# Two stages of a graph and expert kernel run as one pipeline, with part of the layer 2 outputs kept in HBM

**Trace summary.** One profiled execution on the slowest core, in us unless ns is written; L12 is line 12 of the kernel. 1 busy time (PEld: TensorE's weight loads), 2 busy tenths in 40 slices (PEclk: granted clock), 3 DMA queues, 4 the chain that ended last, 5 costly groups with the idle time before them and its releaser, 6 DMA issues.

```text
span 2497.7 us, 31847 instructions
## 1 busy us (share of the span) xinstructions
PE 2464.2 (99%) x11166; PEld 2001.2 (80%) x11166; DVE 1729.5 (69%) x2170; ACT 1156.9 (46%) x1695; POOL 326.7 (13%) x354
## 2 busy tenths in 40 slices
PE   8999999999999999999999999999999999999998
PEld 6666668888888888888888888888888888888887
DVE  6999976666666666666666666666666666666665
ACT  5767754444444444444444444444444444444443
POOL 5777640000000000000000000000000000000000
PEclk9888989999999999999999999999999999999999
DMA  3433410000000000000000000000000000000000
GB/s 109 135 118 122 138 44 18 5 14 17 17 17 17 17 17 17 17 17 17 17 17 8 8 17 17 17 17 17 17 17 17 17 17 17 17 17 4 13 17 17
DMA packets 50621, 74.19 MB, mean 30 GB/s; under 512 B 2930, under 2 KB 42402, under 8 KB 50594
## 3 DMA queue, kind: packets, MB, share of 16 engines
q1 hardware_dynamic: 50290, 73.57, 8.8%
q10 hardware_dynamic: 304, 0.27, 0.0%
HBM read 40.28 MB, written 33.55 MB: 30 GB/s over the span
## 4 chain that ended last, share of the span: by engine, by line
PE 87%; DVE 1%; issue 1%; POOL 1%; ACT 0%; POOLq 0%; ACTq 0%; DVEq 0%
PE bank L933 28%; PE bank L926 28%; PE bank L928 28%; PE bank L919 1%; PE bank L861 1%; PE bank L874 0%; POOL rstd L403 0%; PE bank L910 0%; DVE bn L649 0%; ACT x_buf L545 0%; DVE t_buf L686 0%; DVE t_buf L674 0%; ACT t_buf L490 0%; PE bank L982 0%; POOL var_eps L400 0%
## 5 line engine op out<-in xcount | busy, mean ns | idle before, releaser
L573 ACT ACTIVATE z<-bank,bn_shift,bn_scale 128x512 f32<-128x512 f32 x1024 | 799.2, 781 | 1063.3 <-PE bank L933 1036.3
L762 DVE TENSOR_TENSOR z<-z,w_bcast 128x1024 f32<-128x1024 f32 x256 | 313.6, 1225 | 177.1 <-ACT z L573 177.1
L752 DVE CAST h1h<-z 128x1024 fp32r<-128x1024 f32 x256 | 179.0, 699 | 322.5 <-ACT z L573 322.5
L926 PE MATMUL bank<-h1h,w_hi 128*128 128x512 f32 x1024 | 399.0, 390 | 2.4 <-DVE h1h L752 2.4
L926 PE MATMUL bank<-h2h,w_hi 128*128 128x512 f32 x1024 | 398.5, 389 | 0.9 <-DVE h2h L767 0.9
L928 PE MATMUL bank<-h1h,w_lo 128*128 128x512 f32 x1024 | 398.8, 389 | 0.0
L928 PE MATMUL bank<-h2h,w_lo 128*128 128x512 f32 x1024 | 398.4, 389 | 0.0
L769 DVE TENSOR_TENSOR h2l<-z,h2h 128x1024 fp32r<-128x1024 f32 x256 | 378.3, 1478 | 8.7
L754 DVE TENSOR_TENSOR h1l<-z,h1h 128x1024 fp32r<-128x1024 f32 x256 | 314.7, 1229 | 8.8
L933 PE MATMUL bank<-h1l,w_hi 128*128 128x512 f32 x1024 | 316.3, 390 | 1.0 <-DVE h1l L754 1.0
L933 PE MATMUL bank<-h2l,w_hi 128*128 128x512 f32 x1024 | 315.6, 389 | 0.1
(11 more groups left out here) (124 smaller groups left out, 2783.2 us busy)
## 6 DMA issues: line engine op xcount, KB each, us to landing
x_ring<-in_x_dram SPq DMA_DIRECT2D x32, 512.0 KB, 4.5
x_scratch<-x_buf SPq DMA_DIRECT2D x32, 512.0 KB, 3.1
x_even<-x_scratch SPq DMA_DIRECT2D x16, 512.0 KB, 3.2
x_odd<-x_scratch SPq DMA_DIRECT2D x16, 512.0 KB, 3.3
out_dram<-x_even SPq DMA_DIRECT2D x16, 512.0 KB, 3.0
out_dram<-x_odd SPq DMA_DIRECT2D x16, 512.0 KB, 3.0
w_raw<-in_L_ffn_W_dram SPq DMA_DIRECT2D x16, 256.0 KB, 4.5
w_raw<-in_L_ffn_Wo_dram SPq DMA_DIRECT2D x8, 256.0 KB, 4.7
```

The costliest lines, as they stand in the source:

```text
L573: nc.scalar.activation(z[:, c * R:(c + 1) * R], bank[:, 2 * layer + c, :], ACT.Relu, bias=bn_shift[:, layer, i:i + 1], scale=bn_scale[:, l ...
L752: nc.vector.tensor_copy(h1h[:, e % 2], z1[:]).then_inc(s_h1h, 1)
L762: nc.vector.tensor_tensor(z, z, w_bcast[:, e:e + 1, :].to_broadcast([P, KC * Q, N]), ALU.mult).then_inc(s_z2w, 1)
L926: nc.tensor.matmul(dst, w_at(w_hi, n, e, c, h), hi[:, rows], start=(first and c == 0), stop=False)
```

**Old kernel.**

| what | value |
|---|---|
| time, median of 3 | 2498.47 us (2491.35 to 2500.14) |
| span of the profiled execution | 2497.7 us |
| PE (TensorE) busy | 2464.2 us, 99% |
| DVE (VectorE) busy | 1729.5 us, 69% |
| ACT (ScalarE) busy | 1156.9 us, 46% |
| POOL (GpSimd) busy | 326.7 us, 13% |
| DVE 128x1024 `x1_buf` (line 704), 60 to 340 us, mean of 29 | 2545 ns |
| POOL 128x1024 `acc` (line 428), 60 to 340 us, mean of 28 | 2365 ns |

**Reference program.**

```python
# graph layer, h = layernorm(x)
h_in  = einsum('mn,bnd->bmd', origin * adj, h)
h_out = einsum('mn,bnd->bmd', origin.T * adj, h)
x = x + relu((h_in + edge_bias) * sigmoid(h @ gate_weight + bias_gate)
           + (h_out + out_edge_bias) * sigmoid(h @ out_gate_weight + out_bias_gate)
           + h * sigmoid(h @ loop_gate))
# experts, f = layernorm(x)
w = softmax(mean(f, axis=0) @ Wr + br)                  # (nodes, 8): needs every batch row
h = relu(bn1(einsum('bfd,edh->bfeh', f, W1) + b1))
h = relu(bn2(einsum('bfeh,ehk->bfek', h, W2) + b2))
y = einsum('bfeh,ehd->bfed', h, Wo) + bo
x = x + einsum('bfed,fe->bfd', y, w)
```

**Change tried.** The two stages become three parts. The graph layer's quads now run in slots; from the third slot on, each slot also holds four units (tile, expert) of layers 1 and 2, so that 15 tiles pass these layers while the graph layer runs. Their layer 2 outputs, before the multiplication with `w`, go to HBM (120 blocks of 128x1024). The other 17 tiles then run all three layers, and 15 of them take in, at each expert, also the layer 3 of one spilled tile. Layer 1 and layer 2 share a PSUM bank in that part, to make room for the second pair of layer 3 sums. The normalized `x2` is stored to HBM and loaded back in place of being computed again. The gate logits are computed on VectorE, and TensorE's transposes and small matmuls for them are gone. The low part of layer 1's output is computed on GpSimd. Between the parts shown, the diff is cut.

```diff
+    LAG = 2
+    NS = (NQ - LAG) // 2
+    U0 = NS * E
+    NF = NQ - NS
...
+        def slots(eng, slot):
+            for s in range(-2, RING):
+                slot(s // RING, s % RING)
             with eng.Fori(1, NQ // RING - 1) as k:
                 for j in range(RING):
+                    slot(k, j)
+            for j in range(RING):
+                slot(NQ // RING - 1, j)
...
+        def full_tiles(eng, tile):
+            tile(0, NS, 1, None)
+            tile(1, NS + 1, 0, None)
+            tile(2, NS + 2, 1, 0)
+            with eng.Fori(0, (NS - 3) // 2) as g:
+                tile(g * 2 + 3, g * 2 + (NS + 3), 0, g * 2 + 1)
+                tile(g * 2 + 4, g * 2 + (NS + 4), 1, g * 2 + 2)
+            tile(NF - 2, NQ - 2, 0, NS - 2)
+            tile(NF - 1, NQ - 1, 1, NS - 1)
...
+            def spill(v, slot):
+                sp.wait_ge(s_z2, v * KC + KC)
+                sp.dma_start(z2_dram[bass.ds(v, 1), :, :].rearrange("a p c -> p (a c)"),
+                             z2[:, slot, :]).then_inc(s_zst[slot], 16)
...
+            def load_x2(t, slot):
+                if some(t - 1):
+                    sp.wait_ge(s_xT, t * KC)
+                elif t == 0:
+                    sp.wait_ge(s_bn, 4)
+                sp.wait_ge(s_x2st[slot], (t // 2 + 1) * 16 if isinstance(t, int) else t * 8 + (16 - slot * 8))
+                sp.dma_start(x2_in[:].rearrange("p q d -> p (q d)"),
+                             x2_dram[bass.ds(t, 1), :, :].rearrange("a n c -> n (a c)")).then_inc(s_x2in, 16)
...
+            def load_z2(v, slot):
+                sp.dma_start(z2d[:, slot, :],
+                             z2_dram[bass.ds(v, 1), :, :].rearrange("a p c -> p (a c)")).then_inc(s_zd[slot], 16)
...
+            def weight_lo(m, layer, cols, slot):
+                pool.wait_ge(s_whi, m + 1)
+                nc.gpsimd.tensor_tensor(w_lo[:, layer, cols], w_raw[:, slot, :],
+                                        w_hi[:, layer, cols].bitcast(F32), ALU.subtract).then_inc(s_wlo, 1)
+            def split1_lo(u, par):
+                pool.wait_ge(s_h1h, u + 1)
+                nc.gpsimd.tensor_tensor(h1l[:, par], z1[:], h1h[:, par].bitcast(F32),
+                                        ALU.subtract).then_inc(s_h1l, 1)
...
+            def sum_x2(s, j):
+                pool.wait_ge(s_x2, s + 1)
+                pool.wait_ge(s_acc, s + 1)
+                nc.gpsimd.tensor_tensor(acc[:], acc[:], t_ring[:, j % 2].rearrange("p q d -> p (q d)"),
+                                        ALU.add).then_inc(s_acc, 1)
...
+            def slot(k, j):
+                s = k * RING + j
+                u0 = first_unit(k, j)
+                head = isinstance(s, int) and s < LAG
+                for i in range(4):
+                    if i == 3 and some(s):
+                        if some(s - 2):
+                            pool.wait_ge(s_x2, s - 1)
+                        rsqrt(1, s, mv2[:, j % 2], rstd2[:, j % 2], shift2[:, j % 2])
+                    if some(u0 + i):
+                        split1_lo(u0 + i, i % 2)
+                    if i == 1 and some(s + 2, NQ):
+                        if some(s):
+                            pool.wait_ge(s_h, s + 1)
+                        rsqrt(0, s + 2, mv1[:, j % 2], rstd1[:, j % 2], shift1[:, j % 2])
+                    if i == 0 and some(s - 1):
+                        sum_x2(s - 1, j - 1)
+                    if head and s >= -1:
...
+            def relu(layer, u, e, b0, b1):
+                ready, done = ((s_l1, s_z1), (s_l2, s_z2))[layer]
+                for c in range(KC):
+                    act.wait_ge(ready, u * KC + c + 1)
+                    if c == 0 and layer == 0 and some(u - 1):
+                        act.wait_ge(s_h1l, u)
+                    if c == 0 and layer == 1 and some(u - 2):
+                        if isinstance(u, int) and u < U0 + 2:
+                            act.wait_ge(s_zst[e % 2], u // 2 * 16)
+                        elif b1 == 3:
+                            act.wait_ge(s_zst[e % 2], u * 8 - 8 * (e % 2))
+                        else:
+                            act.wait_ge(s_h2l, u - (U0 + 1))
+                    i = e * KC + c
+                    z = z1[:, c * R:(c + 1) * R] if layer == 0 else z2[:, e % 2, c * R:(c + 1) * R]
+                    nc.scalar.activation(z, bank[:, (b0, b1)[c], :], ACT.Relu, bias=bn_shift[:, layer, i:i + 1],
+                                         scale=bn_scale[:, layer, i:i + 1]).then_inc(done, 1)
...
+            def gate_logits(s, j, half):
+                if half == 0:
+                    dve.wait_ge(s_h, s + 1)
+                    if some(s - 2):
+                        dve.wait_ge(s_gate, s - 1)
+                for q in (2 * half, 2 * half + 1):
+                    for g in range(NG):
+                        n = q * NG + g
+                        if some(s - 1) or n >= 2:
+                            dve.wait_ge(s_prod, s * (Q * NG) + (n - 1))
+                        ins = nc.vector.tensor_tensor_reduce(
+                            out=prod[:, n % 2], in0=h_ring[:, j % 2, q, :], in1=gate_w[:, g, :], scale=1.0,
+                            scalar=gate_b[:, g:g + 1], op0=ALU.mult, op1=ALU.add,
...
+            def make_x1(s, j):
+                dve.wait_ge(s_t3, s + 1)
+                nc.vector.scalar_tensor_tensor(
+                    x_ring[:, j % RING].rearrange("p q d -> p (q d)"),
+                    t_ring[:, j % 2].rearrange("p q d -> p (q d)"), 0.0,
+                    x_ring[:, j % RING].rearrange("p q d -> p (q d)"), ALU.max, ALU.add).then_inc(s_x1, 1)
...
+            def split1_hi(u, par):
+                dve.wait_ge(s_z1, u * KC + KC)
+                if some(u - 2):
+                    dve.wait_ge(s_l2, u * KC - KC)
+                nc.vector.tensor_copy(h1h[:, par], z1[:]).then_inc(s_h1h, 1)
...
+            def slot(k, j):
                 s = k * RING + j
+                u0 = first_unit(k, j)
+                tn = tile_of(k, j) + 1
+                for i in range(4):
+                    if i == 1 and some(s + 2, NQ):
+                        stats_done(0, s + 2)
+                    if some(u0 + i):
+                        split1_hi(u0 + i, i % 2)
+                    if i == 1 and some(s + 2, NQ):
+                        mean_var(0, mv1[:, j % 2])
+                    if i < 2 and some(s):
+                        add_out(s, j, i)
+                    if i == 0 and some(s + 2, NQ):
+                        dve.wait_ge(s_x[(j + 2) % RING], ((s + 2) // RING) * 16 + 16 if isinstance(s, int)
+                                    else (k + (j + 2) // RING) * 16 + 16)
+                        stats(0, x_ring[:, (j + 2) % RING], s + 2)
+                    if i == 1 and isinstance(s, int) and s == -1:
+                        edges()
+                    if i == 1 and some(s):
+                        add_loop(s, j)
+                        make_x1(s, j)
+                    if i == 2 and some(s):
+                        dve.wait_ge(s_x1, s + 1)
+                        stats(1, x_ring[:, j % RING], s)
+                        stats_done(1, s)
+                    if i >= 2 and some(s + 1, NQ):
+                        gate_logits(s + 1, j + 1, i - 2)
+                    if i == 2 and some(s):
+                        mean_var(1, mv2[:, j % 2])
+                    if i >= 2 and j % 2 == 1 and some(tn):
+                        x_lo(tn, j // 2, i - 2)
+                    if isinstance(s, int) and s == 0 and i == 1:
...
+            def split2_deferred(d, e):
+                n = d * E + e
+                dve.wait_ge(s_zd[e % 2], d * (E * 8) + (e // 2 * 16 + 16))
+                weigh(z2d[:, e % 2, :], e).then_inc(s_zdw, 1)
+                dve.wait_ge(s_zdw, n + 1)
+                if some(n - 1):
+                    dve.wait_ge(s_l3d, n)
+                nc.vector.tensor_copy(h2dh[:], z2d[:, e % 2, :]).then_inc(s_h2dh, 1)
+                dve.wait_ge(s_h2dh, n + 1)
+                nc.vector.tensor_tensor(h2dl[:], z2d[:, e % 2, :], h2dh[:].bitcast(F32),
+                                        ALU.subtract).then_inc(s_h2dl, 1)
...
-            def messages(s, k, j, p):
+            def messages(s, j, p):
                 if p == 0:
                     pe.wait_ge(s_h, s + 1)
-                if exists(k, j - 1):
-                    pe.wait_ge(s_t1, s * 2 + p - 1)
-                    pe.wait_ge(s_t2, s * 2 + p - 1)
-                moving = h_ring[:, j % RING, 2 * p:2 * p + 2, :]
+                if some(s * 2 + p - 1):
+                    pe.wait_ge(s_t1, s * 2 + p)
+                    pe.wait_ge(s_t2, s * 2 + p)
...
-                s = k * RING + j
-                if exists(k, j):
-                    messages(s, k, j, 0)
-                if exists(k, j + 1):
-                    pe.wait_ge(s_h, s + 2)
-                    if exists(k, j):
-                        pe.wait_ge(s_hT, s + 1)
-                    for q in range(Q):
```

(238 more changed lines are left out.)

823 lines of the change are left out of this document (372 added, 451 removed).

**Effect.** New time over old: 1.0393, so slower.

The changed kernel takes 2594.17 us (median, 2592.95 to 2595.47) against 2497.19 us, a ratio of 1.0393 with a 95% interval of 1.0378 to 1.0408. It is 3.9% slower. The forecast was 2415 us.

The account below looks back on a forecast made before the run. TensorE was taken to bound the kernel: thirty slots 832 us, fifteen tiles 1350, two more 134, start 60 and end 8 gave 2384 us; 30 us for stops led to 2415 us, range 2365 to 2490.

Parts of the forecast that it names:

- TensorE's sum: Whole kernel: TensorE's work in slots, later tiles, start and end was put at 2384 us, if other engines kept up.
- The tiles that take in the layer 3 of a spilled tile: Behind the slots: fifteen tiles with 384 matmuls and 24 transposes take 90 us each, 1350 us.
- everything behind the slots: After the slots: fifteen tiles 1350 us, two more 134 us, and 8 us for the end; 1492 us.
- The start: Before the thirty full slots: 60 us, with two slots that hold the graph layer alone.
- the allowance of 1 us a slot: In the slots: TensorE at times stops for earlier work on VectorE or POOL; 1 us a slot, 30 us.
- each engine's sum: Work in a slot: TensorE 27.7 us, VectorE about 22 us, POOL (GpSimd) about 17 us.
- The way to a slower kernel: Slots: VectorE and POOL stretch each other, TensorE's clock falls; slots of 33 us give 2540 us; 0.08 chance of slower.
- the chain of h1: Slots, one z1 buffer: ReLU, cast and low part take 5.2 us a unit against 5.5 us of TensorE work.
- The falling clock: Slots, in the slower case: TensorE's clock falls to the 0.91 seen beside such gaps.

**Why the prediction was wrong.**

**The main cause.** The normalized output of the graph layer, x2, is transposed by TensorE in two halves for each tile; ScalarE writes the high part of each half and VectorE the low part, and both halves use one PSUM bank. On VectorE the low part stood behind six gate products, twice for each tile, and TensorE had no other work that it could take in the meantime. It needed the low part for the second half of the transposes, and then for layer 1 of the next tile, and waited 3.7 or 4.7 us and then 5.0 us for an operation of 0.65 us. A tile passes in a pair of slots, so this came once a pair. With nothing changed but this order, the kernel took 2425.9 us in place of 2594.2 us, 2.8% less than the 2497 us before the change, and the waits were 0.2 and 0.5 to 0.9 us. So the merged pipeline as a whole is a gain, and the placement of one operation turned it into a loss.

**TensorE's sum was right.** The forecast counted 27.7 us of TensorE work for a slot, 55.4 us for a pair of slots. With the order mended a pair took 56.6 us. The tiles that take in the layer 3 of a spilled tile were forecast at 90 us and took 89.9 us (from 1543.6 to 1633.6 us, the same transposes of two tiles); everything behind the slots was forecast at 1492 us and took 1512 us (1079.1 to 2591.1 us). The start was put at 60 us and took 70.4 us. (The tile of the kernel before was read as 67.2 us; 1000 us over 14.9 tiles is 67.1 us, which changes the sum by under 4 us.)

**The step that failed was the allowance of 1 us a slot.** The 1 us stood for TensorE's stops in a slot. The slots were forecast at 832 + 30 = 862 us and took 1009 us (70.4 to 1079.1 us), 147 of the 176 us between the forecast and the profiled span. A slot stopped TensorE and slowed it for 6 to 7 us, not for 1 us. The forecast compared each engine's sum with TensorE's (about 22 us for VectorE and 17 us for GpSimd against 27.7 us). VectorE was busy 109.7 us of 200, which is 5.9 slots, so about 19 us in each, and GpSimd about 17 us: the sums were no problem. It followed one chain, the ReLU, cast and low part of h1, layer 1's output, and that chain never held TensorE up: between 400 and 800 us ScalarE waited 62.7 us for the low part of h1, and TensorE had no wait for either part of it. The chain that mattered is the one of the transposed x2: transposes, high part, low part, transposes again, high part, low part, layer 1. It was not followed, though the program order in the diff shows it.

**The size, put together.** In one pair of slots of the changed kernel TensorE waited 4.7 + 5.0 us. The work behind each wait ran at half clock: transposes and eight matmuls from 465.24 to 469.48 us, where full clock needs about 2.2 us, and eight matmuls from 476.47 to 479.86 us in place of 1.8 us. That is 2.0 and 1.6 us more. 55.4 + 9.7 + 3.6 = 68.7 us; measured from one layer 1 wait to the next, 407.31 to 476.47 us, it is 69.2 us. In the pair that follows the first wait is 3.7 us, and the clock falls 1.3 us after it and costs 1.7 us: 55.4 + 3.7 + 5.0 + 1.7 + 1.6 = 67.4 us, as measured.

**The way to a slower kernel was named with the right length and, for the most part, the wrong reason.** Slots of 33 us were foreseen if VectorE and GpSimd stretched each other and the chain of h1 set the slot. That the length came out, 33.6 us on average, is luck. The chain of h1 held nothing up, and with the low part of h1 back on VectorE, which takes GpSimd's largest operation in the slots away from beside it (the gate products' mean falls from 644 to 573 ns), the kernel took 2638.2 us. The stretch has a part: of the products ahead of the first low part two took 1.26 and 1.47 us in place of 0.47 us, and ahead of the second one took 2.56 us, together 3.9 us of the 9.7 us of waiting. It counts only because of the order: with the order mended the products were stretched almost as much (622 ns in the mean, against 644 ns), and the waits were gone. The falling clock was foreseen and did occur, as a consequence of the waits. With a second PSUM bank for the transposes, which frees one of the two waits, the kernel took 2524.4 us: of the 168 us that the order costs, the shared bank adds 70 us, and 98 us come without it.

**VectorE works in the order of its queue.** In the pair of slots just told, the high part that the first 0.65 us operation needed was written at 457.1 us; the operation started at 464.5 us, behind older work until 460.0 us and then behind products that nothing urgent needed. The second operation could have started at 467.0 us, and VectorE was idle from 465.2 to 470.6 us; but a cast that stood ahead of it waited for TensorE, and so it started at 475.7 us. The Trainium skill, "PSUM — Partial Sum Buffer", section "Engine vs sequencer instructions", says that the queue of VectorE is strictly first in, first out; the trace agrees, by these 5.4 us of idle time.

**What to carry to other kernels.**

When stages are merged to fill an engine, comparing busy sums isn't enough. Write down, for every wait of the bounding engine, what stands ahead of the awaited operation in the queue of the engine that makes it, and put operations that the bounding engine waits for ahead of those that only feed a later slot. A PSUM bank that is filled twice in a row needs its reader early both times. A long wait costs more than itself, since TensorE's clock falls behind it: here 8.7 to 9.7 us of waiting in a pair brought 3.3 to 3.6 us of slower matmuls, while waits of 0.2 to 0.8 us brought none.

**What the runs showed of the hardware that was not expected.**

Moving the low part of h1 (1.23 us on VectorE, 2.4 us on GpSimd) gave VectorE nothing in the part behind the slots, where full tiles take in the layer 3 of spilled ones. The multiplication with `w` that follows the cast overlaps with GpSimd. VectorE's timeline in the changed kernel:

```profile
1603.69 3.43 DVE L885 TENSOR_TENSOR z<-z,w_bcast 128x1024 f32<-128x1024 f32 x1
...
1609.02 1.22 DVE L885 TENSOR_TENSOR z2d<-z2d,w_bcast 128x1024 f32<-128x1024 f32 x1
```

and GpSimd's:

```profile
1603.64 2.40 POOL L484 TENSOR_TENSOR h1l<-z,h1h 128x1024 fp32r<-128x1024 f32 x1 [8.98 <-DVE h1h L842]
```

The same operation takes 1.22 us alone and 3.43 us beside GpSimd's, 2.2 us longer, nearly the whole of GpSimd's 2.40 us. Groups of VectorE from 1500 to 2000 us (busy us, mean ns), changed kernel:

```profile
L885 DVE TENSOR_TENSOR z<-z,w_bcast 128x1024 f32<-128x1024 f32 x45 | 136.8, 3039 | 4.5
...
L895 DVE CAST h2h<-z 128x1024 fp32r<-128x1024 f32 x44 | 65.0, 1477 | 4.6 <-PE bank L1044 3.2
```

and the kernel with the low part of h1 on VectorE, order as changed:

```profile
L895 DVE CAST h2h<-z 128x1024 fp32r<-128x1024 f32 x44 | 54.9, 1248 | 2.0
...
L885 DVE TENSOR_TENSOR z<-z,w_bcast 128x1024 f32<-128x1024 f32 x44 | 53.6, 1219 | 0.0
```

VectorE is busy 438 us of 500 with the low part on GpSimd and 402 us with it on VectorE: 54 us of subtractions went away, the multiplications grew by 83 us, and the casts of layer 2 by 10 us, for a reason that was not looked for. The Trainium skill, "GPSIMD Engine Reference", section "Specifications", says that GpSimd shares its SBUF interfaces with VectorE and contends with instructions that have two SBUF inputs; the trace agrees. In the slots the placement on GpSimd was still the better one, by 44 us in the order as changed (2594.2 against 2638.2 us) and by 56 us in the mended order (2425.9 against 2482.0 us). There it takes 4 x 1.23 = 4.9 us off VectorE in a slot and gives back about 2.0 us: in the order as changed the mean of 12 gate products rises from 573 to 644 ns, and that of 4 multiplications of h with the gates from 480 to 774 ns.

The waits of 4.7 and 5.0 us left TensorE at its lower clock, as its matmuls 0.43 us apart show; behind the wait of 3.7 us it started at full clock, fell 1.3 us later and stayed at 0.50 for 3 us. Behind the waits of 0.2 and 0.8 us of the mended order the granted clock stayed at 1.00, and 400 us of slots held 1644 matmuls and transposes in place of 1371. It stayed at 1.00, too, behind waits of 1.5 and 1.7 us, with the order mended and the low part of h1 on VectorE.
